# A graph-network node update: three groups of rows interleaved in one written-out order for each engine, the norms' scale and shift moved to the turned rows, and another order at the borders of the last stage

## The edit

1. `update_rows` has no loop any more. Four orders are written out, one for each engine (`UPDATE_TENSOR`, `UPDATE_SCALAR`, `UPDATE_VECTOR`, `UPDATE_POOL`), and `in_order` runs them for "bodies" -1 to 7. In body b a step marked `+1` belongs to group b + 1, one without a mark to group b, one marked `-1` to group b - 1. PSUM slots go by the position of a step in its engine's list; semaphores are one for each kind of step.
2. The first two norms only subtract the mean and multiply by 1/std on rows (one `tensor_scalar` for each tile, in the place of L708 and L716). Scale and shift are applied by ACT when it takes the turned tile from PSUM (`scaled`, two activations of 128 columns in the place of one copy of 256). The residual `h1 * ln1_w + (ln1_b + f2_b)` is made by POOL in two instructions (in the place of DVE's L765).
3. `attnT`, `xmT`, `h1T` and `h2T` are tiles of their own, x has two buffers. All transfers are SP's: the first loads go ahead of the weights, the other weights come behind the loads of group 1. In the loop over g, SP waits for `attn_ready` of group g + 1 and loads x1 and agg of group g + 2, then x, then stores `xmid` and the table of group g.
4. `weigh_and_sum`: PE does the last two source tiles of a pass (`TOGETHER = 47`) row block by row block, so that the banks are complete one after the other; `KEEP` is 1; DVE's work on the previous pass is spread at every fourth t (`APART`), and the slots go 4, 3, 4 in stretches of 20, 9 and 20 tiles.

```diff
+UPDATE_TENSOR = order(
+    "attn:0+1 table:1-1 f1:6 gru:6-1 xmid:2-1 f1:7 f2:2 xmid:3-1 attn:1+1 f2:3 h2:0 h2:1 f2:4 attn:2+1 f2:5 h2:2 h2:3 "
+    "f2:6 gate:0 table:2-1 gate:1 O:0+1 O:1+1 gate:2 attn:3+1 O:2+1 gate:3 xmid:4-1 attn:4+1 table:3-1 O:3+1 attn:5+1 "
+    "h2:4 gate:4 h2:5 O:4+1 h2:6 attn:6+1 gate:5 O:5+1 h1:0+1 gate:6 h1:1+1 gate:7 gate:8 gate:9 gate:10 h1:2+1 h1:3+1 "
+    "O:6+1 gate:11 gru:0 table:4-1 xmid:5-1 f1:0+1 gru:1 gate:12 xmid:6-1 f1:1+1 h1:4+1 table:5-1 gru:2 table:6-1 "
+    "f1:2+1 gate:13 gate:14 gate:15 h1:5+1 h1:6+1 f1:3+1 f1:4+1 xmid:0 f2:0+1 gru:3 gru:4 f2:1+1 gru:5 xmid:1 f1:5+1 "
+    "table:0")
+UPDATE_VECTOR = order(
+    "mult:0+1 norm1:6 var3:0-1 blend:2-1 mult:1+1 var3:1-1 var3:2-1 reset:3-1 norm3:0-1 norm3:1-1 blend:3-1 norm3:2-1 "
+    "var2:0 var3:3-1 mult:2+1 var2:1 var3:4-1 norm3:3-1 norm2:0 var3:5-1 norm3:4-1 norm2:1 var3:6-1 var2:2 var2:3 "
+    "norm2:2 norm2:3 var2:4 mult:3+1 var2:5 mult:4+1 var2:6 norm2:4 mult:5+1 mult:6+1 var1:0+1 var1:1+1 norm2:5 "
+    "norm3:5-1 var1:2+1 norm2:6 reset:0 var1:3+1 norm1:0+1 norm1:1+1 norm1:2+1 norm1:3+1 norm3:6-1 blend:0 var1:4+1 "
+    "reset:1 var1:5+1 blend:1 norm1:4+1 var1:6+1 norm1:5+1 reset:2")
...
+                for g in range(GROUPS):
+                    if g + 2 < GROUPS:
+                        sp.wait_ge(attn_ready, upto(g + 1, GROUP - 1))
+                        load(x1t[:], x1, g + 2, x1_in)
+                        load(agt[:], agg, g + 2, agg_in)
+                        sp.wait_ge(resid[2], upto(g, GROUP - 1))
+                        load(xt[:, g % 2], x, g + 2, x_in)
+                    sp.wait_ge(xm_ready, upto(g, GROUP - 1))
+                    sp.dma_start(xmid_out[group_rows(g), :].rearrange("(n p) d -> p n d", p=P), xm[:]).then_inc(xmid_stored, 16)
+                    sp.wait_ge(ht_ready, upto(g, GROUP - 1))
+                    sp.dma_start(table_out[group_rows(g), :].rearrange("(n p) d -> p n d", p=P), ht[:]).then_inc(table_stored, 16)
...
+                def scaled(g, what, n, dst, norm):
+                    act.wait_ge(turned[what], upto(g, n))
+                    for k in range(KC):
+                        last = nc.scalar.activation(dst[:, k, n * P:(n + 1) * P], tp[:, TURN_AT[g, what, n] % 2, k * P:(k + 1) * P],
+                                                    ACT.Identity, bias=weights.norms[:, norm, 1, k:k + 1],
+                                                    scale=weights.norms[:, norm, 0, k:k + 1])
...
-        KEEP = 2
+        KEEP = 1
+        APART = 4
+        THREES = 20
+        TOGETHER = TILES - 2
...
+                        pe.wait_ge(low_ready, TILES)
+                        pe.wait_ge(split, J * TILES + TILES)
+                        for r in range(GROUP):
+                            for t in range(TOGETHER, TILES):
+                                last = products(t, r)
```

More of the change, by code:

```diff
@@ L422, in group_rows, with order, in_order @@
     return bass.ds(g * (GROUP * P), GROUP * P)
-UPDATE_STEPS = (
-    ("attn", 0), ("attn", 1), ("O", 0), ("attn", 2), ("O", 1), ("attn", 3), ("O", 2), ("attn", 4), ("O", 3), ("attn", 5),
[3 rows of a table removed]
[L433 to L441, removed]
+def order(steps):
+    out = []
+    for step in steps.split():
+        name, at = step.split(":")
+        shift = 1 if at.endswith("+1") else -1 if at.endswith("-1") else 0
+        out.append((name, int(at[:-2] if shift else at), shift))
+    return tuple(out)
+def in_order(steps):
+    for body in range(-1, GROUPS + 1):
+        for name, n, shift in steps:
+            if 0 <= body + shift < GROUPS:
+                yield body + shift, name, n
+UPDATE_TENSOR = order(
[6 rows of a table added]
+UPDATE_SCALAR = order(
[5 rows of a table added]
+UPDATE_VECTOR = order(
[5 rows of a table added]
+UPDATE_POOL = order(
[3 rows of a table added]
+TURNS = [s for s in in_order(UPDATE_TENSOR) if s[1] in ("attn", "h1", "h2", "gru", "xmid")]
+SUMS = [s for s in in_order(UPDATE_TENSOR) if s[1] in ("O", "f2", "table")]
+HALVES = [s for s in in_order(UPDATE_TENSOR) if s[1] in ("f1", "gate")]
+TURN_AT, SUM_AT, HALF_AT = ({s: i for i, s in enumerate(steps)} for steps in (TURNS, SUMS, HALVES))
 def update_rows(nc, kit, c, weights, x, x1, agg, xmid_out, table_out):
@@ L521, in rows_matmul @@
+                def rows_matmul(g, what, n, lhsT, rhs, chunks, cols, summed):
+                    use = SUM_AT[g, what, n]
+                    if use >= 2:
+                        old_g, old, old_n = SUMS[use - 2]
+                        read = {"O": resid[0], "f2": resid[1], "table": ht_ready}[old]
+                        pe.wait_ge(read, upto(old_g, old_n))
                     for k in range(chunks):
-                        last = nc.tensor.matmul(mo[:, use % 2, 0:cols], lhsT(k), rhs(k), start=(k == 0),
+                        last = nc.tensor.matmul(mo[:, use % 2, 0:cols], lhsT[:, k, n * P:(n + 1) * P], rhs[:, k, :], start=(k == 0),
@@ L534, in step @@
+                for g, what, n in in_order(UPDATE_TENSOR):
                     if what == "attn":
                         pe.wait_ge(attn_ready, upto(g, n))
-                        turn(g, turned(what, n) - 1, lambda k: at[:, n, k * P:(k + 1) * P])
+                        turn(g, what, n, at)
                     elif what == "O":
-                        pe.wait_ge(tp_out, TP * g + turned("attn", n))
-                        first_time(pe, g, weights.first_in, weights.FIRST)
-                        if n < 2:
-                            pe.wait_ge(ht_ready, GROUP * g)
-                        else:
-                            pe.wait_ge(resid, 2 * GROUP * g + n - 1)
@@ L670, in rstd @@
                 def rstd(g, which, n):
[L672 to L684 removed]
+                    pool.wait_ge(var_ready[which], upto(g, n))
@@ L1484, in free_block @@
         def free_block(eng, sem, J, t):
-            back = {0: 3, 1: 3, 2: 3, 3: GROUP}.get(t % GROUP, slots)
-            if not isinstance(J, int) or J * TILES + t >= back:
+            before_t = [u for u in range(t) if slot(u) == slot(t)]
+            back = t - before_t[-1] if before_t else t + TILES - max(u for u in range(TILES) if slot(u) == slot(t))
+            if before_t or J * TILES > 0 or not isinstance(J, int):
                 eng.wait_ge(sem, J * TILES + t + 1 - back)
         def slot(t):
-            return t % GROUP % slots
+            return t % 4 if t < THREES else (t - THREES) % 3 if t < THREES + 9 else (t - THREES - 9) % 4
         def late_spread(t):
```

512 lines of the change are left out of this document (262 added, 250 removed), and 11 rows, old and new, of tables (UPDATE_POOL, UPDATE_SCALAR, UPDATE_STEPS).

## The program it belongs to

```python
# layer 0
x1  = per-node attention over 8 heads of x
agg = segment_sum(x1[src], dst)               # msg = x1[dst] * x1[src], so attn_out = x1 * agg
h   = x + attn_out @ O_w + O_b
h   = layernorm(h) * ln1_w + ln1_b
ffn = relu(h @ f1_w + f1_b) @ f2_w + f2_b
h   = layernorm(h + ffn) * ln2_w + ln2_b
gi, gh = h @ gru_w_ih + b_ih, h @ gru_w_hh + b_hh
r = sigmoid(gi_r + gh_r);  z = sigmoid(gi_z + gh_z);  n = tanh(gi_n + r * gh_n)
x = layernorm(x + (1 - z) * n + z * h)         # "xmid"; no scale or shift here
# layer 1
hh = x @ W;  s, t = hh @ a[:256], hh @ a[256:]
e  = exp(-leaky_relu(s[src] + t[dst]))         # one weight for each edge
x  = layernorm(x + relu(segment_sum(e * hh[dst], src) / segment_sum(e, src)))
```

## Where the time went without the edit

| what | us |
|---|---|
| median of three runs | 2717.25 (2717.07 to 2718.71) |
| the profiled execution | 2720.84, of which the span of the trace is 2719.0 |
| `update_rows`: first multiplication to the last table store | 1148.3 to 1772.9 |
| `weigh_and_sum`: first to last matmul of `acc` | 1796.5 to 2695.6 |

### Its profile

How to read it: one execution, slowest core, us unless ns; L and a number is a source line. 1 busy time by engine, 2 the same in 40 slices (tenths; PEclk the granted TensorE clock), 3 DMA queues, 4 the chain that set the end, 5 groups by cost and what they waited for, 6 DMA issues and landing times. The chain is left out here.

```text
span 2719.0 us, 47787 instructions
## 1 busy us (share of the span) xinstructions
PE 2458.3 (90%) x16048; PEld 1974.5 (73%) x16048; DVE 1999.1 (74%) x3391; ACT 1284.0 (47%) x2092; POOL 494.4 (18%) x530
## 2 busy tenths in 40 slices
PE   3899979999999999688788888879999999999996
PEld 2566657777777777555555555569999999999996
DVE  5899956666666666366666666579989888989896
ACT  3223248888888888332333333345333333333332
POOL 4798940000000000012221222100000000000000
PEclk9999979999999999899999999989999999999998
DMA  3111103232323222412220221066454545454542
GB/s 98 35 45 44 41 38 128 102 128 102 128 102 128 108 122 117 157 38 68 68 68 1 68 68 41 0 157 133 96 121 84 125 81 123 86 120 86 117 91 69
DMA packets 405185, 240.04 MB, mean 88 GB/s; under 512 B 325232, under 2 KB 396784, under 8 KB 398768
## 3 DMA queue, kind: packets, MB, share of 16 engines
q1 hardware_dynamic: 383968, 215.48, 28.9%
q10 hardware_dynamic: 19824, 19.32, 2.2%
q0 software_dynamic: 1248, 3.41, 0.4%
HBM read 48.64 MB, written 110.84 MB: 59 GB/s over the span
## 5 line engine op out<-in xcount | busy, mean ns | idle before, releaser
L1758 PE MATMUL d_acc<-d_rows_high,d_weights_high 128*128 128x258 f32 x2401 | 685.5, 285 | 20.1 <-DVE d_weights_low L1624 14.3
L1759 PE MATMUL d_acc<-d_rows_low,d_weights_high 128*128 128x258 f32 x2401 | 679.4, 283 | 0.0
L1760 PE MATMUL d_acc<-d_rows_high,d_weights_low 128*128 128x258 f32 x2401 | 678.6, 283 | 0.0
L1383 PE MATMUL b_pagg<-x_parts,b_counts 128*128 128x512 f32 x2401 | 656.2, 410 | 0.5 <-ACT b_counts L1424 0.5
L1698 ACT CAST d_weights_high<-d_weights 128x896 fp32r<-128x896 f32 x343 | 322.4, 945 | 534.2 <-PE d_acc L1760 277.6
L1383 PEld LDWEIGHTS b_pagg<-x_parts,b_counts 128*128 128x128 f32 x2401 | 423.5, 189 | 74.3 <-ACT b_counts L1424 1.1
L1758 PEld LDWEIGHTS d_acc<-d_rows_high,d_weights_high 128*128 128x128 f32 x2401 | 455.7, 190 | 28.6 <-DVE d_weights_low L1624 17.9
L1759 PEld LDWEIGHTS d_acc<-d_rows_low,d_weights_high 128*128 128x128 f32 x2401 | 455.7, 190 | 2.2 <-issue 2.2
L1760 PEld LDWEIGHTS d_acc<-d_rows_high,d_weights_low 128*128 128x128 f32 x2401 | 455.9, 190 | 0.0
L1068 DVE TENSOR_TENSOR b_lo_hot<-b_nodes,b_ends 128x1024 bf16<-128x1024 f16 x392 | 271.0, 691 | 210.7 <-PE b_pcounts L1394 210.3
L1624 DVE TENSOR_TENSOR d_weights_low<-d_weights,d_weights_high 128x896 fp32r<-128x896 f32 x343 | 373.2, 1088 | 69.9 <-ACT d_weights_high L1698 69.6
(11 more groups left out here) (157 smaller groups left out, 2607.3 us busy)
## 6 DMA issues: line engine op xcount, KB each, us to landing
edge_counts<-b_counts SPq DMA_DIRECT2D x49, 1568.0 KB, 5.2
node_table<-u_table ACTq DMA_DIRECT2D x7, 903.0 KB, 9.4
qx<-in_x SPq DMA_DIRECT2D x49, 128.0 KB, 2.0
x_table<-x_tile ACTq DMA_DIRECT2D x49, 128.0 KB, 1.7
agg<-b_sums SPq DMA_DIRECT2D x49, 128.0 KB, 4.5
u_x<-x_table SPq DMA_DIRECT2D x7, 896.0 KB, 9.2
u_agg<-agg SPq DMA_DIRECT2D x7, 896.0 KB, 11.5
u_x<-in_x SPq DMA_DIRECT2D x7, 896.0 KB, 5.0
```

Source lines behind the costliest of these rows:

```text
L1383: last = nc.tensor.matmul(pagg[:, o, :], ca[:, o, hi, :], x1_parts[:, hi].rearrange("p m d -> p (m d)"), start=(hi == 0), stop=(hi == TILE ...
L1758: nc.tensor.matmul(acc[:, r, 0:HT], a, high[:, t, :], start=(t == 0), stop=False)
L1759: nc.tensor.matmul(acc[:, r, 0:HT], a, low[:, t, :], start=False, stop=False)
L1760: last = nc.tensor.matmul(acc[:, r, 0:HT], b, high[:, t, :], start=False, stop=(t == TILES - 1))
```

## Forecast, written ahead of the run

Update: a chain between engines, none full; last stage: PE. Six bodies of 69.5 plus four stalls of 13.0 gain 67.5 us, the last stage 16: 83.5 off the 2717.25 median gives 2634, range 2578 to 2675.

## On the chip

Run time went down by 3.5%.

The changed kernel takes 2623.48 us (median of four runs, 2622.26 to 2624.47), beside 2717.66 for the kernel before on the same chip: a ratio of 0.9654, 95% interval 0.9642 to 0.9667, or 94.2 us less. Forecast were 2634, with a range of 2578 to 2675. The profiled execution took 2622.26, its span 2620.5; before it was 2720.84 and 2719.0, so the spans differ by 98.5 us. That is more than 94.2, since the profiled execution of the kernel before lay 3.2 us above its median.

What follows compares the result with a forecast made beforehand.

Steps and rivals of the forecast that it cites:

- a body without stall: Update: one full body takes 69.5 us, set by PE's 69.2 us of work, since nothing in the walk waits.
- landing after table:6: SP's queue: table store, x1 and agg transfers plus last copy and semaphores end 11.7 us after PE's table:6.
- DVE from the product to blend:3, with POOL on it: DVE's list from mult:0 through blend:3: 11.1 us, plus 0.4 for POOL's resid:1 falling on blend:3.
- PE's work in that time: PE between table:6 and gru:3 has six half matmuls, three turns and one f2: 11.6 us.
- the clock: PE in a stall: mostly idle, it is granted a lower clock for part of the time; 1.4 us added.
- a stall: Update, groups 3 to 6: PE waits because x1 and agg load behind a table store; 13.0 us each, four times.
- last stage: Passes shorten from 126.7 to 124.0 us as border and split-weight waits mostly go; 16 us gained, bounds 5 and 23.
- nine tiles on three slots: Last stage's weight slots: nine tiles on three slots, set with other costs against some 2 us saved at jumps back.
- Spread it fits, where crowded it let PE wait: Last stage: DVE's 114 us fit PE's 123.5 at every fourth tile; crowded, PE waited 14.3 us for split weights.
- rival 2: Update: DVE and POOL obstruct each other, a body takes 75 us, 33 us less gained, 2667; chance 0.18.
- Rival 1: Update: x1 and agg arrive in time, the four stalls vanish, 135 us gained, 2582; chance 0.14.
- Fill and drain: Ahead of and behind the six full bodies: as before, change 0, with -5 to +5 us for the range.

Runs made afterwards that it cites:

- experiment 1: Changed kernel, but SP loads x1 and agg of group g + 3 ahead of the stores of xmid and table of group g; 2572.84 us.
- experiment 2: Changed kernel with SP's list untouched; in DVE's list mult:0 and mult:1 of the next group moved behind blend:3 and var2:0; 2574.59 us.
- experiment 6: Kernel of experiment 1 with scale and shift of the first two norms and the residual's bias back on DVE rows, plain ACT copies; 2571.04 us.
- e4: Node update of the kernel before with the new last stage; 2699.35 us, ratio 0.9935 to the kernel before.
- e3: Changed kernel's new node update with the last stage of the kernel before; 2642.77 us, ratio 0.9727 to the kernel before.
- e7: Kernel of experiment 1 with the old border order of PE and KEEP = 2, new slots and new spread kept; 2571.66 us.
- e13: Kernel of experiment 1 with old border order, KEEP = 2 and old spread; of the last stage only the slot pattern is new; 2573.00 us.
- 8: Kernel of experiment 1 with POOL's multiplication of the residual done twice for each tile; 2573.28 us.
- experiment 7: Kernel of experiment 5 with the norms' scale and shift back on rows as in experiment 6; 2568.13 us.
- experiment 5: Kernel of experiment 1 with weights and x of group 0 loaded ahead of group 1's inputs, one x semaphore per buffer; 2564.06 us.
- e8: Kernel of experiment 1 with DVE's work on the previous pass at every second tile again, new border order and slots kept; 2580.93 us.

## Review

### Why the prediction was right, and where it was not

**What held the time in the update.** SP's list was the thing to read, and the forecast named the instruction, its four groups and its victims. Removing the cause gave back 50.6 us in experiment 1, and moving the product alone 48.9 in experiment 2. The terms of the sum, against what was measured:

| term | forecast | measured |
|---|---|---|
| a body without stall | 69.5 (PE's work 69.2) | 68.4 (experiment 1); 68.0 (experiment 6) |
| landing after table:6 | 11.7 | 12.4 |
| DVE from the product to blend:3, with POOL on it | 11.5 | 11.2 |
| PE's work in that time | 11.6 | 11.6 |
| the clock | 1.4 | 1.3 |
| a stall | 13.0 | 13.2, 13.3, 12.8, 11.5 |
| last stage | 16 | 17.0 alone (e4), 19.3 beside the new update (e3), 22.6 by spans |

The body was set 1.1 us too long, 6.6 over six bodies, which is most of the 8.4 us by which the update ended earlier than the 1705.4 forecast. The term that was mis-sized is the price of a matmul: for a half matmul I took 12.27 / 32 = 0.383, a modelled length, which has the modelled end of the last one in it. By starts it is (1382.67 - 1378.16) / 12 = 0.376 us in the rows above; over 96 records that is 0.7 us. f2 was taken in the same way, 0.221 for 0.216, 0.3 us over 56 records. The four stalls come to 50.8 us (each distance of two stores less 68.4) where 52 were forecast; the fourth is the short one, mostly for the reason above. The whole gain, 94.2 us, is 10.7 over the 83.5 forecast, and both parts are on the same side.

**The last stage.** The size of 16 was inside its bounds, near what it was alone, but its causes were partly wrong, and that the size held is in part luck: it was read from the distances of the copies (124.0 us a pass forecast, 124.3 measured), which any cure of the two waits would have given. The prediction gave the end of the border wait to `KEEP` = 1 and to the banks being complete before. That the wait comes from the copies being queued behind ACT's third rounding was read rightly. But the new order and `KEEP` are not needed: with the old ones (e7) there is no wait for `d_y` either, and the time is the same. The slot pattern removes it by itself. Of it the prediction said only that there are nine tiles on three slots, and counted that as a loss. Whether the new order would have removed the wait with the old slots no run shows. "Spread it fits, where crowded it let PE wait" is half right: the crowding costs only where the slots are old (16 us) or the border order is new (8 us); with the new slots alone DVE is in time at every second tile too (e13). I had read the earlier trace rows as a matter of when DVE works, and not of how far ahead it is allowed to work: `free_block` makes it wait for PE to be done with the tile that last held the slot, three tiles back for three of seven in the old pattern, four back for most in the new.

**ACT's part.** The price of a 128-column activation with a scale and a shift for each partition was bounded by half a copy and a whole one, 0.19 to 0.375. It is outside that range (groups by form, 1377 to 1459; busy us, mean ns):

```profile
L663 ACT ACTIVATE u_h1T<-u_tp,norms 128x128 f32<-128x128 f32 x14 | 5.5, 454 | 11.6 <-PE u_tp L571 11.6
...
L656 ACT COPY u_attnT<-u_tp 128x256 f32<-128x256 f32 x7 | 2.6, 375 | 6.1 <-PE u_tp L571 6.0
```

A tile costs 0.80 us where two overlap (0.375 as a copy). It did little harm, 0.35 us a body at the most (experiment 6), since ACT has 38 us to spare in a body. The Trainium skill ("ScalarE: Activation LUTs", What ACT_TABLE_LOAD costs) gives 186 ns + 0.833 ns for each column, and some 93 ns for each operand that holds one value for each partition. By it the activation takes an estimated 186 + 107 + 186 = 479 ns and the copy 399. The trace agrees within 7%, and in the order of the two: the two operands outweigh the columns saved.

**DVE's and POOL's collisions** (rival 2) exist in single instructions and cost nothing in a body that a run could show. L823 took 1.03 us in the stall above, where L825 took 0.63 right behind it. But the views show no gap of PE in experiments 6, 1 and 8, with POOL at 19.7, 27.7 and 33.1 us, and the bodies of 1 and 8 are equally long. The 28 instructions of full rows in a body that the prediction held against this rival are 21 (seven for x + O_b, fourteen for the residual), 15.7 us and not 20. The rule of the Trainium skill ("SBUF — State Buffer", Who interferes with whom), on which that rival rested, agrees with the single instruction, and no body here shows it setting the time. What matters is whether DVE has slack at that place; in experiment 7's fill it had none, and there they show as waits of PE.

**Rival 1**, the transfer hidden, is experiment 1: 2582 forecast for it, 2572.8 measured; the 9 us are six bodies of 1.1 us less and the last stage's extra. **Fill and drain** were set to 0 and hid two things: the first f1 came 2.4 us later than before (1166.35, and 1163.96 before), which the rest of fill and drain, 3 us shorter than before, made good, and 8.8 us (experiment 5 against 1) could be had by the order of the first loads.

**What stays open.** No run kept the old slots beside the new border order, with either spread, so the table lacks two of its eight rows. Where the 3.6 us between the sum of the two halves and the whole come from is not shown, nor what in the new border order costs e1 the 3.2 us of short pauses that e7 does not have.

### What to carry to other kernels

When several groups are interleaved in written-out orders, walk the list of the engine that issues the transfers with the same care as the others: a load that stands behind a store is as late as the store, and the price is set by what is queued behind the first instruction that uses it, so either the load goes ahead or the user goes behind the work that can run without it. Where a wait for a buffer's content recurs, look first at which earlier tile held its slot, that is how far ahead the producer is allowed to be; here one line of slot arithmetic was worth as much as a new order and a new spread together. And price an instruction, and a pause, between two starts in the timeline, not by modelled lengths.

### What the runs showed of the hardware

- Two activations of 128 columns with scale and shift for each partition (0.454 us each, 0.80 together) cost twice a single copy of 256 columns (0.375).
- In a stall the granted clock was 0.72 over 4 us in which PE did nothing and 0.50 over the next 4, and a stall that the waits put at 9.0 us (6.8 + 1.7 + 0.5) lengthened the body by 13.3. In the body of experiment 1 shown, where the view has PE busy throughout, the clock stayed at 1.00.
- Matmuls of 258 columns start 0.12 us after each other in the last stage and are drawn 0.28 us long. Of e8's 16.9 us of pauses by starts the view shows 9.6.
- One x1 and agg pair behind a table store had landed 12.4 us after PE was done with table:6, 11.7 after the store was issued. In SP's queue ahead of the store (experiment 1) no wait for it shows behind the first table store.
